# Wo loaded during the last two heads and split under the first products, a later Q/K store, a new order in the last feed-forward group, and groups without a loop

### What is the reference?

```python
def attn(x):                                   # Wq, Wk, Wv, Wo: 1024 x 1024
    q, k, v = rotary(x @ Wq), rotary(x @ Wk), x @ Wv      # 16 heads of 64
    logits = where(causal, q @ k.T, -1e9) / sqrt(64)
    return (softmax(logits) @ v) @ Wo
def ffn(x):                                    # codes 0..15, a scale for each 64 weights
    Wg, Wu, Wd = dequant_nf4(gate), dequant_nf4(up), dequant_nf4(down)
    return (silu(x @ Wg.T) * (x @ Wu.T)) @ Wd.T
x = x + layernorm(attn(layernorm(x)))
x = x + layernorm(ffn(layernorm(x)))
```

### What was edited?

The buffers of attention, of the output projection and of the feed-forward are laid over one another by hand, in tiles that live on from stage to stage (`head0`, `ring`, `shared`, `wo_ahead`, `maxima`). On that rest five changes. The last Q/K store is issued in attention's block, behind the loads of head 1; GpSimd no longer waits for the stores; the loads of head 1's low halves and of head 2 wait for a quarter and a half of head 0's score groups. Wo's eight tiles are loaded in two lots during the last two heads. ScalarE and VectorE split two of them before, and six behind, the first transposed tile, and the first row tile's products go tile by tile of Wo, each waiting for its own. The load of the first gate/up weights comes later in the stage. The feed-forward's groups are written out instead of looped over, and the last group has another order of products, evictions and additions.

```diff
 # Q/K block
-                        store(t, u)
+                        if (t, u) != (KT - 1, 1):
+                            store(sp, t, u)
 # attention block, sync
                 load_ring(sp, 1)
+                store(sp, KT - 1, 1)
                 for u in range(2):
                     sp.wait_ge(d_qk.sems[u], d_qk.done(KT))
+                sp.wait_ge(s_S.sem, s_S.room(NGH // 4))
                 load_low(sp, 1)
+                sp.wait_ge(s_S.sem, s_S.room(NGH // 2))
...
                     if head + 2 < HEADS:
                         load_ring(sp, head + 2)
+                    else:
+                        early = head == HEADS - 2
+                        for k in (2, 3, 4, 5) if early else (0, 1, 6, 7):
+                            sp.dma_start(wo_raw[k], wo_v[:, k, :]).then_inc(d_wo.sems[0 if early else 1], 16)
 # attention block, gpsimd
-                for u in range(2):
-                    pool.wait_ge(d_qk.sems[u], d_qk.done(KT))
 # output projection, sync
-                for k in range(KT):
-                    if k == KT - 1:
-                        for m in range(2):
-                            for part in range(2):
-                                sp.dma_start(wgu[0][:, m, part, :].rearrange("p (q c) -> p q c", c=CH),
-                                             gu_dram[m, part].rearrange("q p c -> p q c")).then_inc(d_gu.sems[0], 16)
-                    sp.wait_ge(s_wolo.sem, s_wolo.room(k))
-                    sp.dma_start(xres[:, k % 2, :], wo_v[:, k, :]).then_inc(d_wo.sems[k % 2], 16)
-                sp.wait_ge(s_wolo.sem, s_wolo.done(KT - 1))
...
+                    if i < 2:
+                        sp.wait_ge(s_wolo.sem, s_wolo.done(i))
                     sp.dma_start(xres[:, u, :], x_tiles[bass.ds(i, 1)].rearrange("a p e -> p (a e)")
                                  ).then_inc(d_xr.sems[u], 16)
...
-                pipeline(sp, step, 2, 2, ST)
+                for n in range(-2, ST + 2):
+                    step(Step(n))
+                    if n == 2:
+                        sp.wait_ge(s_wolo.sem, s_wolo.done(KT - 1))
+                        for m in range(2):
+                            for part in range(2):
+                                sp.dma_start(wgu_first[:, m, part, :].rearrange("p (q c) -> p q c", c=CH),
+                                             gu_dram[m, part].rearrange("q p c -> p q c")).then_inc(d_gu.sems[0], 16)
 # output projection, tensor
-                pe.wait_ge(s_wolo.sem, s_wolo.done(KT - 1))
+                def product(u, n, k):
+                    for a, b in ((0, 0), (0, 1), (1, 0)):
+                        mm = pe.matmul(ap4[:, u, n, :], oT[:, u, a, k, :], wo_pair[:, b, k, n * CH:(n + 1) * CH],
+                                       start=(k == 0 and a == b), stop=(k == KT - 1 and a == 1))
+                    return mm
...
+                        if i == 0:
+                            for k in range(KT):
+                                pe.wait_ge(s_wolo.sem, s_wolo.done(k))
+                                for n in range(2):
+                                    mm = product(u, n, k)
+                        else:
+                            for n in range(2):
+                                for k in range(KT):
+                                    mm = product(u, n, k)
 # output projection, scalar (vector likewise with the low halves)
-                for k in range(KT):
-                    a.wait_ge(d_wo.sems[k % 2], d_wo.done(k // 2))
-                    a.activation(wo_pair[:, 0, k, :], xres[:, k % 2, :], ACT.Copy,
-                                 scale=col(wfac, O_)).then_inc(s_wohi.sem, 1)
+                def weights(tiles):
+                    for k in tiles:
+                        a.activation(wo_pair[:, 0, k, :], wo_raw[k], ACT.Copy, scale=col(wfac, O_)
+                                     ).then_inc(s_wohi.sem, 1)
+                for n in range(2):
+                    a.wait_ge(d_wo.sems[n], d_wo.done(0))
...
-                pipeline(a, step, 2, 3, ST)
+                weights(range(2))
+                for n in range(-2, ST + 3):
+                    step(Step(n))
+                    if n == -1:
+                        weights(range(2, KT))
 # feed-forward: groups, and the last of them
-        def groups(eng, body):
-            with eng.Fori(0, (NG - 3) // 2) as it:
-                for par in range(2):
-                    body(it * 2 + par, par, False, False)
-            for g in range(NG - 3, NG):
+        def groups(body):
+            for g in range(NG):
                 body(g, g % 2, g == NG - 1, g == NG - 2)
-                ev += [("ADD", 0, 0, SC), ("EV", 4), ("ADD", 1, 0, SC), ("EV", 5), ("EV", 6), ("ADD", 2, 0, 3),
-                       ("EV", 7), ("ADD", 2, 3, SC), ("ADD", 3, 0, SC)]
+                ev += [("EV", 4), ("ADD", 0, 0, SC), ("EV", 5), ("ADD", 1, 0, SC), ("EV", 6), ("ADD", 2, 0, 2),
+                       ("EV", 7), ("ADD", 2, 2, SC), ("ADD", 3, 0, SC)]
...
                     gate_up(1, both)
-                    down(0, all_rows)
                     if last:
                         gate_up(2, [0])
+                        down(0, all_rows)
+                        gate_up(2, [1])
                         down(1, all_rows)
-                        gate_up(2, [1])
                         gate_up(3, [0])
-                        down(2, range(3))
+                        down(2, range(2))
                         gate_up(3, [1])
-                        down(2, range(3, SC))
+                        down(2, range(2, SC))
                     else:
+                        down(0, all_rows)
```

More of the change, by code:

```diff
@@ L268, in build @@
         xq, xk, q2, k2 = ([head0[:, n, :]] for n in range(4))
[L269 to L273, removed]
+        maxima = sb("maxima", [P, 2 * P], F32, c23)
+        mx = maxima[:, 0:ST * SC].rearrange("p (t c) -> p t c", t=ST)
+        nm = maxima[:, 64:64 + 2 * ST].rearrange("p (u t) -> p u t", u=2)
+        shift = maxima[:, 96:98]
+        rinv = maxima[:, 98:102].rearrange("p (u j) -> p u j", u=2)
+        m16 = maxima[0:ST, P:2 * P].bitcast(F16).rearrange("p (u q) -> p u q", u=2)
         d_X = loads("d_X", RING, 3)
@@ L814, in build, with store @@
         s_rlo = signal("s_rlo", 2)
+        def store(sp, t, u):
+            sp.wait_ge(s_rlo.sem, s_rlo.done((t * 2 + u) * SC + SC - 1))
+            for part in range(2):
+                for odd in range(2):
+                    for h in range(2):
+                        r0 = (odd * 2 + h) * HALF
+                        sp.dma_start(
+                            qk_dram[u, bass.ds(t * 2 + h, 1), part, odd * HALF:(odd + 1) * HALF, :]
+                            .rearrange("a r s -> (a r) s"),
+                            r_pair[r0:r0 + HALF, u, part, :]).then_inc(d_qk.sems[u], 16)
         FIRST_J = 4
@@ L827, in load @@
                                  ).then_inc(d_wt.sems[u], 16)
-                def store(t, u):
-                    sp.wait_ge(s_rlo.sem, s_rlo.done((t * 2 + u) * SC + SC - 1))
-                    for part in range(2):
[L832 to L838, removed]
                 sp.dma_start(cos_sb[:, :], cos).then_inc(d_tab.sems[0], 16)
@@ L1002, in slots @@
                 slot(y, at_slot(y))
-        c3 = ctx.enter_context(ExitStack())
[L1005 to L1011, removed]
+        shared = sb("shared", [P, 8, S], F16)
+        probs = shared[:, 0:2, :].bitcast(F32)
+        pt_pair = shared[:, 2:6, :].rearrange("p r (a c) -> p r a c", a=2)
+        q2.append(shared[:, 6, :])
+        k2.append(shared[:, 7, :])
+        assert P_RING == 2 and PT_RING == 4 and 2 * GROUP == S
+        ring = sb("ring", [P, RING - 1, 2, S], F16)
+        for r in range(RING - 1):
+            xq.append(ring[:, r, 0, :])
+            xk.append(ring[:, r, 1, :])
+        wo_ahead = sb("wo_ahead", [P, 2, S], F16)
+        wo_raw = [t.bitcast(F32) for t in (head0[:, 2, :], head0[:, 3, :], wo_ahead[:, 0, :], wo_ahead[:, 1, :],
+                                           ring[:, 0, 0, :], ring[:, 0, 1, :], ring[:, 1, 0, :], ring[:, 1, 1, :])]
+        c3 = ctx.enter_context(ExitStack())
+        assert RING == 3 and (HEADS - 3) % RING == 1 and (HEADS - 2) % RING == 2 and KT == 8
+        d_wo = loads("d_wo", 2, 4)
+        wo_v = wo.rearrange("(k p) n -> p k n", p=P)
         st3 = ps("st3", [P, 2, GROUP], F32, c3)
@@ L1196, in build @@
         c3.close()
-        c23.close()
-        wgu = [sb("wgu0", [P, 2, 2, KT * GW], F16)]
         c4 = ctx.enter_context(ExitStack())
[L1206 to L1210, removed]
+        oT = head0[:, 0:2, :].rearrange("p n s -> p (n s)").rearrange("p (u a k c) -> p u a k c", u=2, a=2, k=KT)
+        xres = head0[:, 2:4, :].bitcast(F32)
+        st4 = maxima[:, 0:72].rearrange("p (u c) -> p u c", u=2)
+        wo_pair = shared[:, :, :].rearrange("p (a r) s -> p a (r s)", a=2).rearrange("p a (k n) -> p a k n", k=KT)
+        wgu_first = ring
+        xn = wo_ahead[:, :, :].bitcast(F32)
```

(64 more changed lines are left out.)

### Where does the old version spend its time?

How to read it: one execution, slowest core, us unless ns; L and a number is a source line. 1 busy time by engine, 2 the same in 40 slices (tenths; PEclk the granted TensorE clock), 3 DMA queues, 4 the chain that set the end, 5 groups by cost and what they waited for, 6 DMA issues and landing times. The chain is left out here.

```text
span 2875.9 us, 53085 instructions
## 1 busy us (share of the span) xinstructions
PE 2677.1 (93%) x19664; PEld 1467.5 (51%) x19664; DVE 2098.0 (73%) x3526; ACT 1816.1 (63%) x2473; POOL 633.1 (22%) x415
## 2 busy tenths in 40 slices
PE   3999999979999999849979999999999999999987
PEld 1544444458888888725534444444444444444433
DVE  6975666568777887436657787878788787887876
ACT  3713333369999999922237676676767667676752
POOL 0100000058888888801120000000000000000015
PEclk9999999999999999969989999999999999999998
DMA  4353322131111211032211111111111111111125
GB/s 150 110 172 109 88 71 84 55 78 42 43 51 52 54 53 39 6 114 86 86 63 54 47 50 53 52 52 46 54 49 52 49 55 53 51 51 47 51 79 184
DMA packets 83791, 196.95 MB, mean 68 GB/s; under 512 B 13264, under 2 KB 17744, under 8 KB 83280
## 3 DMA queue, kind: packets, MB, share of 16 engines
q1 hardware_dynamic: 83536, 193.58, 21.7%
HBM read 157.81 MB, written 35.72 MB: 67 GB/s over the span
## 5 line engine op out<-in xcount | busy, mean ns | idle before, releaser
L1569 PE MATMUL gp<-region,wgu 128*128 128x512 f16 x4032 | 877.8, 380 | 5.5 <-DVEq L1693 3.6
L493 ACT ACTIVATE dequant<-dequant,offsets 128x512 f32<-128x512 f32 x992 | 658.9, 713 | 88.4 <-DVE dequant L522 46.2
L1569 PEld LDWEIGHTS gp<-region,wgu 128*128 128x128 f16 x4032 | 394.6, 98 | 483.8 <-issue 10.1
L1028 POOL TENSOR_TENSOR pt_pair<-probs,pt_pair 128x1024 f16<-128x1024 f32 (+1 forms) x256 | 522.9, 2071 | 117.1 <-ACT probs L1157 107.9
L1590 PE MATMUL yp<-wd,inter 128*128 128x512 f16 x2016 | 451.3, 382 | 19.2 <-DVE wd L540 9.7
L328 DVE TENSOR_REDUCE mx<-sx 128x1 f32<-128x512 f32 (+3 forms) x640 | 362.8, 604 | 102.2 <-PE sx L318 69.5
L440 POOL TENSOR_TENSOR st<-st,eps 128x1 f32<-128x1 f32 x64 | 15.2, 237 | 1712.2 <-DVE st L1242 1472.7
L1152 ACT ACTIVATE pt_pair<-st,coef 128x1024 f16<-128x1024 f32 (+1 forms) x320 | 321.3, 1004 | 49.6 <-PE st L1085 43.4
L522 DVE TENSOR_TENSOR dequant<-dequant 128x512 f32<-128x512 f32 x496 | 341.9, 689 | 13.8 <-ACT dequant L493 0.5
L869 PE MATMUL pq<-region,ht 128*128 128x512 f16 x1536 | 339.8, 380 | 2.9 <-DVEq L923 2.9
L1157 ACT ACTIVATE probs<-st,coef 128x1024 f32<-128x1024 f32 (+1 forms) x320 | 321.1, 1003 | 19.7 <-POOL pt_pair L1028 19.4
(11 more groups left out here) (141 smaller groups left out, 3501.9 us busy)
## 6 DMA issues: line engine op xcount, KB each, us to landing
qk_pairs<-r_pair SPq DMA_DIRECT2D x128, 128.0 KB, 2.3
dequant<-in_down_codes SPq DMA_DIRECT2D x42, 256.0 KB, 3.1
dequant<-in_down_scales SPq DMA_DIRECT2D x84, 128.0 KB, 3.3
dequant<-in_gate_codes SPq DMA_DIRECT2D x40, 256.0 KB, 3.0
dequant<-in_gate_scales SPq DMA_DIRECT2D x80, 128.0 KB, 3.2
dequant<-in_up_codes SPq DMA_DIRECT2D x40, 256.0 KB, 3.1
dequant<-in_up_scales SPq DMA_DIRECT2D x80, 128.0 KB, 3.4
xt<-in_x SPq DMA_DIRECT2D x16, 512.0 KB, 5.4
```

What stands on the lines that cost most here:

```text
L493: a.activation(line[:, k % 4, :], code7, ACT.Identity, scale=slope, bias=offsets[:, k:k + 1]).then_inc(s_L.sem, 1)
L1028: eng.tensor_tensor(pt_pair[:, n0(u, g) % PT_RING, 1, 0:w], probs[:, n0(u, g) % P_RING, 0:w], pt_pair[:, n0(u, g) % PT_RING, 0, 0:w], ALU. ...
L1569: mm = pe.matmul(gp[:, e % 2, m, :], wgu[par][:, m, a, col0:col0 + P], xnT[:, b, k, tok], start=(k == 0 and a == b), stop=(k == KT - 1 and ...
```

### How fast was the old version?

| stretch of the span, us | what runs | TensorE busy, us | its granted clock |
|---|---|---|---|
| 570 to 575 | end of Q/K | 3.73 of 5 | 1.00 |
| 575 to 580 | seam Q/K to attention | 0 of 5 | 0.72 |
| 580 to 600 | first slots of attention | 10.19 of 20 | 0.50, 0.75, 1.00, 0.77 |
| 1150 to 1190 | end of attention (DMA share 0.04) | 36.53 of 40 | 1.00 |
| 1230 to 1260 | Wo loaded and split | 0 of 30 | 0.50 |
| 1260 to 1270 | first transposes | 6.38 of 10 | 0.50 |
| 1300 to 1400 | output projection | 100.00 of 100 | 1.00 |
| 1500 to 2600 | feed-forward groups | 1085.53 of 1100 | 1.00 |
| 2770 to 2790 | last group | 9.35 of 20 | 0.94, 0.55 |
| 2790 to 2860 | last group (VectorE busy 48.64) | 64.16 of 70 | 1.00 to 0.80 |

### What was predicted before the run?

The prediction took TensorE as nearly full inside the stages and waiting at four seams, so closing gaps there shortens the kernel: 27 + 6 + 10 + 2 = 45 us off 2878.6, so 2834 us, range 2822 to 2852.

### What happened to the run time?

Faster: a run takes 1.7% less time than it did.

The changed kernel took 2829.73 us (median of 4 runs, 2828.5 to 2832.5) against 2878.91 us before (4 runs, 2877.53 to 2880.68): ratio 0.9834, 95% interval 0.9822 to 0.9846, 49 us less. The span of the profiled execution fell from 2875.9 to 2827.1 us.

What follows compares the result with a forecast made beforehand.

Steps and rivals of the forecast that it cites:

- Wo, 27 us forecast: Start of the output projection: loading Wo during the last two heads removes TensorE's 33.3 us wait for Wo; saving 27 us.
- the first product begins some 10 us after the stage opens: Output projection: first transposes start at once, the first product some 10 us after opening, part of it at the lower clock.
- The seam from Q/K to attention: Between Q/K and attention: eight issues fewer in the first wait, GpSimd not waiting for stores; 6 us of 13.7 saved.
- The last group's order: Last feed-forward group: a gate/up product in front covers the 10.7 us down-weight wait, remaining rows part of inter's; saving 10 us.
- VectorE is busy but not full afterwards: Last feed-forward group: the reason given for the 10 us saving from the new order.
- The groups without a loop: Feed-forward groups: writing them out saves TensorE's issue wait of 1.9 us; saving 2 us.
- The strongest way to slower: Written-out code of eleven groups fetched too late, stopping TensorE some 5 us a group: 55 us, 2889 us; chance slower 0.03.

### Why was the prediction right?

The main cause of the measured 49 us is Wo. Before, TensorE stood still for 33.3 us at the start of the output projection, until the last of eight Wo tiles was loaded and split; after, it waits 1.3 us for the block to open. With Wo loaded and split at the start of the projection again, and all other parts of the change in place, the kernel took 2862.65 us instead of 2829.73, and the wait was 33.1 us again. Three things make up the 32 us: some 16.5 us are transfers, which now run during the last two heads; 4.8 us are the four gate/up loads that stood in front of the eighth tile (with these alone moved behind, the wait was 28.3 us); and 10.5 us are the split, which now runs under the first transposes and the first product (with Wo loaded early but the split ahead of the transposes again, 2841.29 us and an 11.8 us wait).

The prediction said 2834 us, 45 us less; the direction, the range and the main place were right. Its four terms, against what the runs gave:

- **Wo, 27 us forecast, 32 us measured.** The path was right, the size too small. The step "the first product begins some 10 us after the stage opens" was too slow: it began 6.6 us after, since two ScalarE passes of 1.1 us fit beside the first transposes, and the other six tiles never kept the product waiting. From the first transpose to the first product both kernels need the same 6.1 to 6.2 us, so the whole 33.3 us wait but 1.3 us was gain. That the gate/up loads held up the eighth tile was not seen, though the trace before had it: ScalarE's last idle time for a transfer was 6.0 us, the one before it 3.0 us.
- **The seam from Q/K to attention, 6 us forecast, 6 us measured.** Right. With that seam alone put back the kernel took 2835.41 us, and from the last Q/K product to the first product with V it took 23.2 us instead of 17.5. The path was the forecast one, eight issues fewer ahead of attention and GpSimd not waiting for the stores. Before, SyncE took 3.58 us to issue the eight stores ahead of attention's block, and GpSimd then waited for stores to land. GpSimd's first memset in attention, in its timelines from 570 to 610 us, before and after:

```profile
584.23 1.80 POOL L1057 MEMSET k<- 64x2048 f16 x1 [350.75 <-DMA qk_pairs<-r_pair]
577.03 1.80 POOL L1075 MEMSET shared<- 64x2048 f16 x1 [343.59 <-POOLq L829]
```

  The memset started 10.5 us after the last Q/K product before and 5.0 us after it now, and the first product with V follows it by 13.1 and 12.5 us. How much each of the seam's edits gives was not separated.
- **The last group's order, 10 us forecast, 3.6 to 4.7 us measured** (by the two traces, and with the old order alone put back, 2834.79 us). The failed step is that the gain stands in full because "VectorE is busy but not full afterwards". The wait for the down weights (10.7 us) and the one for `inter` (5.8 us), the gate/up results that the down products read, did go, but TensorE ran into waits of 11.7 us for VectorE's additions, for it may run only four results ahead of them (`yp` has four buffers). The longest, 5.3 us, stands where VectorE had three things to do in order: the statistics of the last of four rows, the eviction of the next gate/up product (with ScalarE in between), and only then the next addition. This is VectorE's timeline there in the kernel after:

```profile
2757.70 0.21 DVE L1264 TENSOR_SCALAR maxima<-maxima,coef 128x1 f32<-128x1 f32 x1 [0.93 <-POOL maxima L443]
2757.95 0.21 DVE L1266 TENSOR_SCALAR maxima<-maxima 128x1 f32<-128x1 f32 x1
2759.99 0.69 DVE L1760 TENSOR_TENSOR shared<-sg,shared 128x512 f16<-128x512 f32 x1 [1.83 <-ACT shared L1676]
2760.72 0.76 DVE L1772 SCALAR_TENSOR_TENSOR sg<-gp,coef,sg 64x512 f32<-64x512 f32 x1
2762.81 0.69 DVE L1757 TENSOR_TENSOR shared<-sg,shared 64x512 f16<-64x512 f32 x1 [1.33 <-ACT shared L1673]
2763.53 1.29 DVE L1738 TENSOR_TENSOR region<-yp,region 128x512 f32<-128x512 f32 x2
```

  The next addition (line 1738) starts at 2763.5 us, and TensorE goes on at 2764.3. VectorE is busy 91.8 of 130 us in that group, 71%, which says little here: what counts is the order of the work on VectorE. That other orders would give back more was not tried.
- **The groups without a loop, 2 us forecast, about 4 us measured.** The failed step took the cost of the loop to be TensorE's own issue waits alone, 1.9 us. ScalarE paid too: at each of the last three turns it stopped 2.1 to 2.6 us and loaded two activation tables of 1.28 us, and the down weights came late. The waits before showed it, in a row that the forecast did not use (TensorE, 1320 us to the end):

```profile
PE yp L1590 <- DVE wd L540: 9.7, 4, 5.5
```

  The longest of its four waits stands in the first group, with or without a loop; the other three, 4.2 us, stand in groups 2, 4 and 6, each the first of a turn of two groups. Against it the written-out groups have 1.5 us more of waits for additions, 5.2 instead of 3.7 us. So from the first gate/up product to the last group the change saved 4.1 us; with the loop alone put back (2834.52 us, 9 table loads instead of 2) 3.8 us came back.

That the sum came within 5 us is in part luck: Wo and the groups together were forecast 7 us too low, the last group some 6 us too high, and 3 us of the 49 are the clock and the spread ahead of the output projection. The strongest way to slower, that TensorE stops some 5 us a group for the written-out code, was worked out from no row, and it did not happen: no issue wait of TensorE is left in the groups.

At the start of the output projection the clock gave back nothing by itself. Before, the granted clock was 0.50 (1.2 GHz) from 1230 to 1260 us with TensorE idle, and the first transposes and products ran at that level. After, these rows (TensorE, its weight loads, VectorE, ScalarE, GpSimd, then the clock) show it just as low for the same work:

```profile
1210.00:1220.00 10.00, 5.92 (x130) 5.15 (x130) 4.84 (x11) 6.15 (x9) 6.19 (x4) 0.99 0.02 3
1220.00:1230.00 10.00, 7.42 (x25) 4.63 (x26) 9.15 (x8) 9.80 (x10) 0.00 (x0) 0.50 0.35 107
1230.00:1260.00 30.00, 30.00 (x148) 14.63 (x147) 15.39 (x26) 4.62 (x5) 2.27 (x6) 1.00 0.12 39
```

From the first transpose to the end of the first row tile's product it took 18.0 us before and 18.6 us after. The shorter stop saved the idle time, not the slow start behind it.

The Trainium skill, page "DMA: Bandwidth & Descriptors", section "Rules for kernel authors", advises to issue a transfer early and to wait for it late. The runs agree, with 21.3 us for the early loads here; and they show the other half: 10.5 us more came from the arithmetic behind the transfer, which had to leave the wait as well.

### What carries over to other kernels?

At a seam of two stages, list everything that stands between the last instruction of one and the first of the next on the engine that limits, and split it by cause: transfer, other transfers in front of it in the queue, and conversion. For Wo the three were 16.5, 4.8 and 10.5 us, and moving the transfers alone left a third. When a wait is removed by reordering, look up what the engine that ended it does next: in the last feed-forward group 16.4 us of TensorE's waits for VectorE gave way to 13.2 us of others for the same VectorE.

### What did the hardware show that was not expected?

- In the loop over the feed-forward groups ScalarE reloads its tables. At each of the four turns it loaded tables twice, 1.28 us each, ahead of the first pass over the codes and ahead of the first Silu, and in the last three turns it stood still 2.1 to 2.6 us before the first of the two. The same passes written out need no such load at the start of a group (9 loads in the kernel with the loop, 2 without). The Trainium skill, page "ScalarE activation tables: per-element evaluation and per-set limits", section "Table sets in the compiler and the runtime", says that table loads are placed block by block, which fits loads that stand once in a loop's body. The 1283 ns that the same page of the Trainium skill gives for one load, in its section "What a function is on this engine", agree with the 1.28 us here.
- GpSimd stands still for 8.5 us (9.1 us before, 8.9 us with the seam from Q/K to attention put back) between its first memset in attention and its first subtraction, and the profile names nothing that ended it. Its first input from ScalarE was written 2.8 us into that time (1.2 us before), so the input does not explain the rest. In all eight kernels the first product with V follows the start of that memset by 12.0 to 13.1 us, while the memset starts at 577.0 to 584.2 us; so its start moved the chain behind it. What GpSimd does in that time no run here shows.
